# State space of a fused block: products with B on TensorE instead of GpSimd and VectorE, and image carries of the text cores as sums over tokens

## The edit

The one function becomes two, one for each role.

On both, B is projected with tokens on partitions (`b_tok`). GpSimd makes diagonal matrices from it, 8 instructions of 128x1024 for the 16 states, used by both chunks. The products with B are then fp32 matmuls: weights are delta*x with tokens on partitions, the moving side is a diagonal of 128 columns, and the result, channels by tokens, stays in PSUM. One pair of states takes eight such matmuls. The spreads of B, their copies by ScalarE and the multiplications by VectorE and GpSimd go. Decays are kept in SBUF.

On image cores delta*x is turned by TensorE and copied by ScalarE, once a chunk. The scans, the products with C and the sums over states stay as they are (scans read PSUM in place of SBUF).

On text cores u and x (the inputs of softplus and of delta*x) are projected with tokens on partitions, tile by tile, with the bias as a matmul of one row. A triangular matmul (`suffix`) gives for every image token the sum of delta over the later tokens; its exponential is the decay up to the last image token, so a carry is a plain sum over tokens: 32 scans of 128x512 become 32 instructions that multiply and sum. Text units run among the image groups of the second chunk and not behind them all.

```diff
+def state_space_image(signal, t, area, psum, w, y_ft):
...
+            def times_b(g):
+                c, j = g // pairs, g % pairs
+                if j == 0:
+                    pe.wait_ge(turned_kept, c + 1)
+                if c == 0:
+                    pe.wait_ge(diagonal_done, j + 1)
+                if g >= 2:
+                    pe.wait_ge(scan_done, 2 * (g - 1))
+                for i in range(tiles):
+                    for s in range(2):
+                        last = pe.matmul(scan_input(2 * g + s)[:, i * P:(i + 1) * P], dx_tok[c][:, i * P:(i + 1) * P],
+                                         diagonals[j][:, i, s, :], start=True, stop=True)
+                last.then_inc(bx_full, 1)
...
+            turn_dx(0)
+            times_b(0)
+            spread_c(0)
+            summed = 0
+            for u in range(n_units):
+                if u in during:
+                    project(during[u])
+                if u == TURN_AT:
+                    turn_dx(1)
+                if u % 2 == 0 and u // 2 + 1 < n_units // 2:
+                    times_b(u // 2 + 1)
+                if u + 1 < NS:
+                    spread_c(u + 1)
+                while summed <= u - (6 if u < NS else 3):
+                    sum_states(summed)
+                    summed += 1
...
             softplus(0)
             delta_x(0)
-            input_of(0)
-            for u in range(len(units)):
+            for u in range(n_units):
                 if u == SOFTPLUS_AT:
                     softplus(1)
                 elif u == DX_AT:
                     delta_x(1)
                 elif u in ONE_AT:
                     one_more(ONE_AT.index(u))
-                input_of(u + 1)
-                scans(u)
+                scan(u)
...
         @block.gpsimd
         def _(pool):
+            def diagonal(j):
+                pool.tensor_tensor(diagonals[j], w["ident"][:, :].unsqueeze(1).unsqueeze(1).to_broadcast([P, tiles, 2, P]),
+                                   b_tok[:, :, 2 * j:2 * j + 2].unsqueeze(3).to_broadcast([P, tiles, 2, P]), ALU.mult)\
+                    .then_inc(diagonal_done, 1)
+
+            pool.wait_ge(b_kept, 1)
+            diagonal(0)
...
+            for j in range(1, pairs):
+                diagonal(j)
+            for u in range(last_unit):
+                if u < NS:
+                    pool.wait_ge(c_kept, u + 1)
+                pool.wait_ge(scan_done, u + 1)
+                pool.tensor_tensor(states_of(u), states_of(u), c_sb[u % NS], ALU.mult).then_inc(hc_done, 1)
...
+def state_space_text(signal, t, area, psum, w, y_ft):
...
+    events = [("image", 0, j) for j in range(pairs)]
+    for j in range(pairs):
+        events.append(("image", 1, j))
+        if j % 2:
+            events.append(("text", 0, j // 2))
+    events += [("text", 1, i) for i in range(packs)]
...
+            def by_token(kind, weights, a):
+                c = int(kind[1])
+                for i in range(tiles):
+                    to = x1_text if kind == "x1" and i == txt else home(kind)[:, i * P:(i + 1) * P]
+                    for k in range(KC):
+                        last = pe.matmul(to, y_ft[:, k, i * P:(i + 1) * P], weights[:, k, a + c * P:a + (c + 1) * P],
+                                         start=k == 0, stop=k == KC - 1 and kind[0] != "u")
+                    if kind[0] == "u":
+                        if c == 0 and i == 0:
+                            pe.wait_ge(constants_set, 3)
+                        last = pe.matmul(to, one_row, dt_row[:, c * P:(c + 1) * P], start=False, stop=True)
+                return last
...
+            def suffix(c):
+                if c:
+                    pe.wait_ge(d_full, 4)
+                else:
+                    pe.wait_ge(d_full, 1)
+                    pe.wait_ge(constants_set, 4)
+                for i in reversed(range(image)):
+                    last = pe.matmul(suffix_banks[c][:, 0:(i + 1) * P], delta[:, c, i * P:(i + 1) * P],
+                                     later[:, (image - 1 - i) * P:], start=i == image - 1, stop=i == 0)
+                last.then_inc(suffix_full, 1)
...
+                for i in range(image):
+                    for s in range(2):
+                        last = pe.matmul(inputs(2 * g + s)[:, i * P:(i + 1) * P], dx[:, c, i * P:(i + 1) * P],
+                                         diagonals[j][:, i, s, :], start=True, stop=True)
+                last.then_inc(bx_full, 1)
...
+            def text_times_b(c, i):
...
+                pe.matmul(text_banks[v % 2], dx[:, c, text_cols], text_diagonal[:, i * PACK:(i + 1) * PACK, :],
+                          start=True, stop=True).then_inc(text_full, 1)
...
+            def image_decays(c, j):
+                for n in range(2 * j, 2 * j + 2):
+                    u = c * NS + n
+                    if u >= N_DECAY:
+                        act.wait_ge(carried, u - N_DECAY + 1)
+                    if n == 0:
+                        act.wait_ge(suffix_full, c + 1)
+                    act.activation(decay_sb[u % N_DECAY], suffix_banks[c], ACT.Exp, scale=w["a_rep"][:, c, n:n + 1])\
+                       .then_inc(decayed, 1)
...
+            def carry(c, j):
+                g = group(c, j)
+                dve.wait_ge(bx_full, g + 1)
+                for s in range(2):
+                    u = 2 * g + s
+                    dve.wait_ge(decayed, u + 1)
+                    dve.tensor_tensor_reduce(
+                        out=inputs(u), in0=inputs(u), in1=decay_sb[u % N_DECAY], scale=1.0,
+                        scalar=0.0, op0=ALU.mult, op1=ALU.add, accum_out=carries[:, u:u + 1]).then_inc(carried, 1)
```

More of the change, by code:

```diff
@@ L811, in layers @@
                                spent_near=bias_k[:, :, :].rearrange("p h x -> p (h x)"),
-                               spent_late=late[:, late_at["wfc"]:late_at["wproj"]])
-            gz, res_at, ln_g, ln_b = state_space(signal, n_tiles * P, out_tiles[0] * P, t, area, psum, ssm_weights,
-                                                 y_ft)
+                               spent_late=late[:, late_at["wfc"]:late_at["wproj"]],
+                               spent_parts=bias_parts[:, :, :, :].rearrange("p h s x -> p (h s x)").bitcast(F32),
+                               dx_tok=[spent_qkv[:, a:a + KC * E] for a in (0, 2 * KC * E)])
+            state_space = state_space_text if out_tiles[0] else state_space_image
+            gz, res_at, ln_g, ln_b = state_space(signal, t, area, psum, ssm_weights, y_ft)
             runs = runs_of(out_tiles)
@@ L1022, in attention @@
             (block, high_done, mid_in, mid_done, parts_done, parts_out0, parts_out1, parts_out2, parts_out3,
-             v_full, v_out, extra_full, extra_out, ones_set, stack_in0, stack_in1, stack_in2, full, biased, exp_done,
+             v_full, v_out, extra_out, ones_set, stack_in0, stack_in1, stack_in2, full, biased, exp_done,
              value_done, max_done, split_done, turn_done, kept, den_ready, den_done, chain,
@@ L1430, in attention @@
     return bproj
-def state_space(signal, tokens, first_out, t, area, psum, w, y_ft):
-    cols, out_cols = slice(0, tokens), slice(first_out, tokens)
-    n_out = tokens - first_out
+def state_space_image(signal, t, area, psum, w, y_ft):
+    tokens, tiles, pairs = TOK_IMG, TOK_IMG // P, NS // 2
+    cols = slice(0, tokens)
     xs, at = area(0, [KC, L])
@@ L1454, in state_space @@
     SLOT = 512
-    N_DECAY, N_REP = 3, 2
     banks = [psum[:, i * SLOT:(i + 1) * SLOT] for i in range(8)]
[L1457 to L1505, removed]
+    c_banks, sum_banks = banks[4:6], banks[6:8]
+    n_units = KC * NS
+    last_unit = n_units - 1
     def words(region, at, n, size):
         return [region[:, at + i * size:at + (i + 1) * size] for i in range(n)], at + n * size
+    NH, N_DECAY = 8, 4
     hs, at = words(w["spent_bias"], 0, NH, SLOT)
[L1511 to L1517, removed]
@@ L1550, in state_space @@
[L1550 to L1557, removed]
+    c_sb, _ = words(w["spent_bias"], at, NS, SLOT)
+    diagonals = words(w["spent_late"], 0, pairs // 2, 2 * SLOT)[0] + words(w["spent_near"], 0, pairs // 2, 2 * SLOT)[0]
@@ new lines, in state_space_image, with scan_input @@
+    diagonals = [d.rearrange("p (i n t) -> p i n t", i=tiles, n=2) for d in diagonals]
+    decay_sb, at = words(w["spent_parts"], 0, N_DECAY, SLOT)
+    b_tok = w["spent_parts"][:, at:at + tiles * NS].rearrange("p (i n) -> p i n", i=tiles)
+    dx_tok = w["dx_tok"]
+    def scan_input(u):
+        return banks[u % 4]
+    def states_of(u):
+        return hs[u % NH]
+    HOME = dict(u0=0, bt=2048, x0=512, bc=1024, u1=3072, x1=3584, z0=3584, z1=3584)
+    leading, during = ["u0", "bt", "bc", "x0", "u1", "x1"], {9: "z0", 14: "z1"}
@@ L1558, in state_space, with c_item_bank @@
+    kinds = [*leading, *during.values()]
+    Z_AT, EXP_AT, SOFTPLUS_AT, DX_AT, TURN_AT = (12, 17), 2, 7, 9, 12
+    ONE_AT, INVERT_AT, SILU_AT = (11, 16), (14, 19), (13, 18)
```

(181 more changed lines are left out.)

450 lines of the change are left out of this document (355 added, 95 removed).

## What the kernel has to compute

```python
xz = x_in @ W_in
x, z = (xz[..., :D], xz[..., D:])
proj = x @ W_x
delta_raw, B_ssm, C_ssm = proj[..., :D], proj[..., D:D + N], proj[..., D + N:]
delta = jax.nn.softplus(delta_raw @ W_dt + b_dt)
A = -jnp.exp(A_log)
dA = jnp.exp(jnp.einsum('bld,dn->bldn', delta, A))
dBx = jnp.einsum('bld,bln->bldn', delta * x, B_ssm)
def step(h, inp):
    dA_t, dBx_t, C_t = inp
    h = dA_t * h + dBx_t
    y_t = jnp.einsum('bdn,bn->bd', h, C_t)
    return (h, y_t)
_, ys = jax.lax.scan(step, h0, xs)
y = jnp.moveaxis(ys, 0, 1) + x * D_param
y = y * jax.nn.silu(z) @ W_out
```

## Baseline

| | before |
|---|---|
| time, median of 3 (lowest to highest) | 380.17 us (378.9 to 385.7) |
| profiled execution: its own time, span | 378.89 us, 377.2 us |
| spans of the image cores 0, 2, 4, 6 | 368.7, 365.9, 366.6, 367.1 us |
| spans of the text cores 1, 3, 5, 7 | 373.2, 377.2, 371.7, 372.8 us |
| mean granted TensorE clock, image / text cores | 0.893 to 0.907 / 0.821 to 0.847 |
| slowest core (3), busy: TensorE, VectorE, ScalarE, GpSimd | 73%, 63%, 45%, 50% |
| state space on core 3, from 275 to 345 us: busy TensorE, VectorE, ScalarE, GpSimd | 27.1, 63.7, 49.1, 46.7 us of 70 |
| state space on core 0, from 235 to 325 us: the same | 63.6, 68.0, 47.3, 63.4 us of 90 |

### One profiled run, no edit

One profiled execution on the slowest core, in us unless ns is written; L12 is line 12 of the kernel. 1 busy time (PEld: TensorE's weight loads), 2 busy tenths in 40 slices (PEclk: granted clock), 3 DMA queues, 4 the chain that ended last, 5 costly groups with the idle time before them and its releaser, 6 DMA issues. The chain is left out here.

```text
span 377.2 us, 4473 instructions; the slowest of 8 cores (365.9 to 377.2 us)
## 1 busy us (share of the span) xinstructions
PE 274.5 (73%) x1489; PEld 151.1 (40%) x1489; DVE 237.7 (63%) x530; ACT 167.9 (45%) x333; POOL 190.3 (50%) x147
## 2 busy tenths in 40 slices
PE   6898579888699986888699689999853351156373
PEld 1787441243223232332243355888530110046262
DVE  0853639878723697689545261468394999999510
ACT  1133543263255343745488333142558594594030
POOL 6650035009999999999300215150024587867120
PEclk9999865589756898999699899999996555559869
DMA  5796599100000558000300000000100000000000
GB/s 179 232 284 178 168 213 301 19 0 3 1 0 0 118 68 249 0 16 0 117 1 2 0 2 0 0 2 0 30 0 0 0 2 0 0 1 0 1 2 20
DMA packets 13855, 20.80 MB, mean 55 GB/s; under 512 B 6025, under 2 KB 10809, under 8 KB 13314
## 3 DMA queue, kind: packets, MB, share of 16 engines
q1 hardware_dynamic: 12850, 19.13, 19.1%
q10 hardware_dynamic: 976, 1.33, 1.3%
HBM read 18.01 MB, written 2.50 MB: 54 GB/s over the span
## 5 line engine op out<-in xcount | busy, mean ns | idle before, releaser
L1316 DVE CUSTOM_DVE_ANT_0 psum<-psum,bias_q 128x640 f32<-128x640 f32 x80 | 64.8, 843 | 26.4 <-PE psum L258 26.0
L1420 ACT ACTIVATE arena<-psum 128x640 f32<-128x640 f32 x60 | 41.1, 703 | 38.5 <-DVE psum L1333 33.8
L1333 DVE TENSOR_TENSOR psum<-psum,bias_q 128x384 f32<-128x384 f32 (+1 forms) x60 | 31.2, 527 | 25.7 <-PE psum L1260 25.5
L258 PE MATMUL psum<-arena 114*128 114x512 bf16 (+1 forms) x160 | 42.7, 367 | 5.8 <-DMA arena<-qk_dram 1.6
L1260 PE MATMUL psum<-arena 114*128 114x128 bf16 (+3 forms) x152 | 36.7, 315 | 13.0 <-ACT arena L1420 9.4
L1536 POOL TENSOR_TENSOR bias_k<-bias_q,arena 128x512 f32<-128x512 f32 x26 | 32.7, 1277 | 19.9 <-ACT bias_q L1722 15.6
L1602 PE MATMUL psum<-arena,picks 96*128 96x128 bf16 (+1 forms) x59 | 15.7, 383 | 36.3 <-ACT bias_q L1722 18.6
L1843 DVE TENSOR_TENSOR_SCAN late<-psum,bias_k 128x512 f32<-128x512 f32 x32 | 37.3, 1208 | 5.5 <-ACT psum L1716 3.8
L1716 ACT ACTIVATE psum<-arena,a_rep 128x512 f32<-128x512 f32 (+1 forms) x64 | 32.0, 529 | 16.8 <-DVE late L1843 13.2
L1279 PE MATMUL psum<-arena 128*32 128x512 f32 (+1 forms) x240 | 32.9, 495 | 0.9 <-ACT y_ft L1420 0.9
L240 POOL TENSOR_TENSOR arena<-arena 128x384 f32<-128x384 f32 (+2 forms) x24 | 15.0, 624 | 36.3 <-ACT arena L233 36.1
(11 more groups left out here) (189 smaller groups left out, 578.3 us busy)
## 6 DMA issues: line engine op xcount, KB each, us to landing
bias_q<-strip_dram SPq DMA_DIRECT2D x4, 768.0 KB, 7.7
arena<-qk_dram SPq DMA_DIRECT2D x16, 160.0 KB
arena<-in_x SPq DMA_DIRECT2D x4, 512.0 KB, 8.8
arena<-qk_dram SPq DMA_DIRECT2D x16, 80.0 KB
wfc<-in_wfc SPq DMA_DIRECT2D x1, 1024.0 KB, 17.4
wpj<-in_wpj SPq DMA_DIRECT2D x1, 1024.0 KB, 9.4
late<-in_wfc SPq DMA_DIRECT2D x1, 1024.0 KB, 7.1
late<-in_wpj SPq DMA_DIRECT2D x1, 1024.0 KB, 9.9
```

The source lines that it names most:

```text
L258: last = pe.matmul(out[:, a:min(a + 512, n)], lhsT, rhs[:, a:min(a + 512, n)], start=start, stop=stop)
L1316: dve.tensor_tensor_reduce(out=slot(e)[:, 0:L], in0=slot(e)[:, 0:L], in1=bias_q[:, w0:w0 + L], scale=1.0, scalar=LOWEST, op0=ALU.add, op1= ...
L1333: dve.tensor_tensor(ps, ps, near[:, g * HG + hh, x0:x0 + q1 - q0], ALU.add)\
L1420: act.activation(probs[n % NP][:, 0:tokens], slot(e)[:, 0:tokens], ACT.Exp).then_inc(exp_done, 1)
```

## A guess before measuring

Text cores, limited by VectorE, set the end; they would shorten by about 10 us to about 365, leaving image cores near 367 slowest. With 2 us between span and time and some spread: 371 us, range 362 to 381.

## On the chip

Run time went up by 3.5%.

The kernel became slower: 392.69 us, median of 4 (389.97 to 394.66), against 382.07 us for the kernel before in the same comparison. The ratio is 1.035, with an interval of 1.028 to 1.042. Times are medians over all executions, ratios and their intervals (95%) compare only those in which no cores of a die were slowed. The forecast was 371 us. In a later comparison the new kernel took 394.68 us against 381.24 us.

The account below looks back on a forecast made before the run.

Parts of the forecast that it names:

- TensorE's overlap on image cores: Image cores: TensorE's some 65 us plus some 6 us wait fit a stretch of about 80 us; gain 0 to 4 us.
- the flow of states: TensorE, 16 pairs of states: eight matmuls of 0.22 us each make 1.8 us a pair, 28 us in all.
- text cores shorten by 10 us: Text cores' state space: VectorE, TensorE and ScalarE limit together at 45, near 50 and 42 us; stage about 10 us shorter.
- the work behind the first suffix sum: Text cores: pairs, by-token projections, suffix sums, text products and sums bring TensorE near 50 us behind the first suffix sum.
- The stated end of the worst text core: Slowest text core, 377.2 us before: its stage shortens by about 10 us, to about 365 us.
- the rival: Both roles: TensorE strict limit at lower clock, pairs 42 us not 28, image cores near 382, time 384 us; slower: chance 0.12.
- The prices of a product at full clock and of a carry: 128-column fp32 matmul on TensorE 0.22 us; text cores' multiply-and-sum on VectorE 0.7 us instead of a 1.21 us scan.
- twice the size: Image cores: GpSimd trades 16 products for 8 diagonals of twice the size, ahead of its first product with C.
- the expected 6 us of waiting for the first products with C: Image cores: GpSimd makes all diagonals before its first product with C, so TensorE's early sums wait some 6 us.
- Its price at the low clock: Rival's TensorE at clock 0.50: six records a us, 0.33 us a matmul, 42 us for the pairs.

## Looking back

### Why the prediction was wrong

The forecast was 371 us, between 362 and 381 us; the kernel took 392.7 us and got slower by 3.5%.

**The main cause.** On image cores TensorE took over 36.7 us of products with B. In core 4's stage it had been busy 63 of 90 us (235 to 325 us) and is now busy 91 of 110 us (235 to 345 us). It became the engine that the others wait behind, and its own idle time now counts. The stage, from the first projection to the output projection, grew by 18.6 us, to 108.1 us. Two runs show both halves of this. With the products in bf16 (12.2 us in place of 36.7), and the order of all waits kept, the stage fell to 90.6 us and the time to 379.8 us. With the products kept in fp32 and two orders changed (diagonals behind delta*x; z taken and inverted earlier), the stage fell to 91.4 us and the time to 379.9 us. With the old state space on image cores alone the time was 378.4 us. So the loss needs both: the added work, and an order of the small tasks that stops or slows TensorE and VectorE.

**Step that failed: TensorE's overlap on image cores.** The forecast summed TensorE's work at full clock, some 65 us and 6 us of waiting, set it against a stretch of about 80 us and expected 0 to 4 us of gain; the stage grew by 18.6 us. The work itself was judged well: at full clock the eight matmuls of a pair of states hold TensorE for 1.78 us, from their start to the next instruction, against 1.8. From such starts at full clock I estimate 63 us for all its work between the first product and the last sum (16 pairs, 32 sums of 0.86 us, the spreads of C, two projections of z, one turn). But TensorE needed 86 us for it on core 4; it was busy for 73 of them, so 13 us were idle and about 10 us went to the lower clock (us, busy, granted clock):

```profile
257.43:343.60 86.17, 73.34 (x348) 0.90 0.00 1
```

TensorE's timeline in the middle of this stretch, kernel after (start us, us, engine, line):

```profile
290.23 0.60 PE L1551 MATMUL psum<-ident,arena 128*128 128x128 f32 x4
294.50 2.48 PE L1574 MATMUL psum<-bias_k,wqkv 128*128 128x128 f32 x16 [3.68 <-DVE bias_q L1759]
296.77 0.63 PE L1560 MATMUL psum<-arena,picks 96*128 96x512 bf16 x1
297.20 1.91 PE L1588 MATMUL psum<-bias_q,ident 128*128 128x512 f32 x2
...
303.53 3.78 PE L1534 MATMUL psum<-y_ft,late 128*128 128x512 f32 x4 [3.17 <-DVE arena L1743]
307.10 3.12 PE L1574 MATMUL psum<-late,wqkv 128*128 128x128 f32 x16
...
312.00 1.95 PE L1574 MATMUL psum<-late,wqkv 128*128 128x128 f32 x16
```

The same stretch on VectorE:

```profile
292.54 0.69 DVE L1736 TENSOR_SCALAR psum<-arena 128x512 f32<-128x512 f32 x1 [7.16 <-ACT arena L1645]
...
301.31 0.70 DVE L1741 TENSOR_TENSOR psum<-psum,arena 128x512 f32<-128x512 f32 x1 [4.74 <-ACT arena L1652]
```

TensorE waits 3.7 us for a scan that VectorE could not start, because VectorE, in order, stood for 7.2 us before z's gate (L1736) waiting for ScalarE, which had still to copy the turned delta*x that TensorE made only at 290.2 us. After that stop the products took 2.48 us and the sum 1.91 us; at full clock they are 1.95 and 1.02 us. The second stop costs 3.2 us and then 1.9 us on a projection (3.78 against 1.88) and 1.2 us on the products (3.12 against 1.95). Windows of TensorE over the same core (us, busy, granted clock):

```profile
285.00:295.00 10.00, 6.32 (x34) 1.00 0.00 0
295.00:305.00 10.00, 6.83 (x22) 0.72 0.01 2
305.00:315.00 10.00, 10.00 (x43) 0.77 0.00 1
315.00:325.00 10.00, 10.00 (x48) 1.00 0.01 2
```

Each of these two stops is paid twice, as idle time and as slow work after it. Taking z earlier, and nothing else, removed 8.7 us of the stage. In the kernel before, the same waits for z were 3.9 us on core 4 and not 19.5.

**Step that was missing: the time to the first scan.** The forecast summed the flow of states and left its start out; the start alone, from the first projection to the first scan, grew by 10.4 us (12.5 to 22.9). Before, a spread of B and one product of 0.7 us led from delta*x to the scan. Now TensorE turns delta*x, ScalarE copies it and eight matmuls run, on core 4 at clock 0.50, after TensorE had stood idle for 3.0 us; they took 3.8 us on all four image cores. Timeline of the start, all engines, kernel after, core 4:

```profile
253.29 2.27 DVE L1731 TENSOR_TENSOR arena<-arena 128x512 f32<-128x512 f32 x1
...
255.62 1.12 PE L1551 MATMUL psum<-ident,arena 128*128 128x128 f32 x4 [3.01 <-DVE arena L1731]
256.77 0.60 ACT L1669 ACTIVATE wqkv<-psum 128x512 f32<-128x512 f32 x1 [2.76 <-PE psum L1551]
...
257.43 3.79 PE L1574 MATMUL psum<-late,wqkv 128*128 128x128 f32 x16 [0.69 <-ACT wqkv L1669]
...
261.25 1.22 DVE L1759 TENSOR_TENSOR_SCAN bias_q<-bias_parts,psum 128x512 f32<-128x512 f32 x1 [5.68 <-PE psum L1574]
```

From the start of delta*x to the first scan: 8.0 us, where the kernel before took 1.5 us. And delta*x itself takes 2.27 us, as GpSimd makes diagonals at that time; with seven of the eight diagonals behind it, it took 0.69 us, the first scan came 5.5 us earlier and the whole stage was 8.4 us shorter. The Trainium skill, in "SBUF — State Buffer", section "SBUF: two separate sides", says that GpSimd and VectorE share one pair of ports as an exclusive lock, which a VectorE instruction with two SBUF inputs needs too when the GpSimd instruction reads SBUF. The traces agree: 2.27 us beside the diagonals, 0.69 us without. The other part of the longer start, 6.4 us on core 4, lies ahead of delta*x: there the new projection of B by tokens took 3.4 us, the projection of B and C 6.2 us at a clock near 0.57 instead of 3.6 us, and the steps of softplus ran beside diagonals too.

**Step that failed: text cores shorten by 10 us.** The instruction that multiplies and sums was sized well, 0.72 us against an estimate of 0.7, and from the first carry to the output projection core 3 did gain 15 us (70.9 to 56.1). But the first carry came 32.1 us after the first projection, where the first scan had come after 14.3 us. The suffix sum stands in TensorE's queue behind all projections by token, and on this core most of these ran at the low clock. TensorE on core 3, kernel after (us, busy, granted clock):

```profile
270.00:276.00 6.00, 6.00 (x22) 0.50 0.12 28
276.00:288.00 12.00, 12.00 (x61) 0.55 0.00 1
288.00:296.00 8.00, 8.00 (x56) 1.00 0.00 0
```

Eighteen of these 26 us ran at half clock or just above it, though TensorE never paused in them. On core 5 the same work up to the suffix sum took 21.6 us, against 27.8 us here, at a higher mean clock:

```profile
266.44:288.05 21.61, 21.61 (x144) 0.92 0.05 13
```

The forecast counted only the work behind the first suffix sum, and so what was lost ahead of the first carry was in no term: 17.8 us on core 3, of which 6.2 us go with the clock, and 11.6 us on cores 5 and 7. So the stage became longer on cores 1 and 3 (85.9 to 88.1 and 85.1 to 88.1 us) and shorter on cores 5 and 7 (86.0 and 85.2 to 81.8 us). The slowest text core gained nothing: with image cores as before, the time was that of the kernel before (ratio 0.999). The stated end of the worst text core, about 365 us, was also 2 us below its own sum, 377.2 less 10.

**What held, and the rival.** The prices of a product at full clock and of a carry held. Diagonals took 1.9 to 2.3 us each and not the 2.6 us implied by twice the size, and the expected 6 us of waiting for the first products with C did not show: TensorE's sums waited 0.5 us for GpSimd in all. What GpSimd's diagonals did cost, the slower VectorE beside them, was in no term. The forecast also named a way to 384 us: TensorE as the strict limit on all cores at the low clock, with image cores at 382 us. It had the right engine and, near 387 us, nearly the right image cores, but another mechanism: most products ran at full clock, and stops, the slow work behind each, and the start made the loss. Its price at the low clock, 0.33 us a matmul, was too low: eight took 3.79 us at clock 0.50, so 0.47 us each.

### What to carry to other kernels

Moving work to a less busy engine is not free when that engine feeds the others in order: add up its work over the whole stage, and if the sum comes near the stage's length, count each wait that it shares with the others as time that may be lost. Then the order of the small side tasks (here the gate of z, and when GpSimd makes its tables) is worth as much as the work itself: here 16.7 us from two changed orders, against 17.5 us from products cut from 36.7 to 12.2 us. And price the start apart from the flow: count the hops from the last shared input to the first product of the new path, at the clock that an engine has after waiting.

### What the runs showed of the hardware

- Beside GpSimd multiplications of 128x1024 from SBUF, VectorE instructions of 128x512 with two SBUF inputs took 2.27 us instead of 0.69 us, and the GpSimd instructions up to 2.35 us instead of 1.90 us. Two softplus steps beside the first diagonal took 2.61 us together, where the kernel before took 1.42 us.
- Eight fp32 matmuls of 128 columns lasted 1.95 to 2.05 us at full clock and 3.79 us at clock 0.50; the same eight in bf16 lasted 0.63 us at full clock. These durations hold a tail that overlaps the next instruction. From start to the start of the next it was 1.78 us in fp32 and 0.46 us in bf16, so fp32 cost 3.9 times bf16. The Trainium skill, in "FP8 and Floating Point Precision", section "TensorE Precision Notes", says that true fp32 takes four passes; the traces agree, if a bf16 matmul takes one. The rows of core 4, first the kernel after:

```profile
312.00 1.95 PE L1574 MATMUL psum<-late,wqkv 128*128 128x128 f32 x16
313.78 4.46 PE L1588 MATMUL psum<-bias_q,ident 128*128 128x512 f32 x10
```

And the kernel with the products in bf16:

```profile
302.74 0.63 PE L1574 MATMUL psum<-bias_k,wqkv 128*128 128x128 bf16 x8
303.20 1.93 PE L1589 MATMUL psum<-bias_q,ident 128*128 128x512 f32 x4
```

- TensorE was busy without a gap for 18 us and was still granted 0.50 to 0.55 (text core 3 of the changed kernel, 270 to 288 us).
